# Weight products of a second attention moved into two layer norms, and the first attention's values product moved behind its logits

**Profile.** The page is one execution under the profiler, slowest core; times in us unless marked ns, Lnnn a source line. Parts: engine busy times, 40 slices in busy tenths (PEclk is TensorE's granted clock), DMA queues, the critical chain, the costliest instruction groups (busy, mean ns, idle before and its releaser), DMA issues.

```text
span 318.9 us, 5600 instructions
## 1 busy us (share of the span) xinstructions
PE 259.1 (81%) x2216; PEld 211.2 (66%) x2216; DVE 212.9 (67%) x502; ACT 97.7 (31%) x224; POOL 40.1 (13%) x77
## 2 busy tenths in 40 slices
PE   1067996998987899999999799797877699808496
PEld 1047885998976377778777688684655476508484
DVE  0769288439434287987989756938578446998841
ACT  0045033124541441111113453345402233857000
POOL 6042010013402000000000029143000000000000
PEclk9999996895899799999999999899999699956699
DMA  7933029400080000000000000000000000000001
GB/s 179 299 64 67 2 60 309 129 4 0 3 296 3 1 2 0 0 0 2 0 1 0 2 0 4 2 0 2 3 2 0 0 0 2 0 0 1 0 33 45
DMA packets 16148, 12.10 MB, mean 38 GB/s; under 512 B 4603, under 2 KB 15578, under 8 KB 16122
## 3 DMA queue, kind: packets, MB, share of 16 engines
q1 hardware_dynamic: 13864, 10.01, 11.4%
q10 hardware_dynamic: 2258, 1.73, 1.8%
HBM read 11.13 MB, written 0.61 MB: 37 GB/s over the span
## 4 chain that ended last, share of the span: by engine, by line
PE 60%; DVE 24%; ACT 5%; DMA 5%; issue 4%; ACTq 0%; DVEq 0%
PE bank L1603 50%; DMA sqr<-in_L_tok_ln_b 5%; PE bank L1699 3%; DVE part L1445 2%; PE bank L1598 2%; DVE st L976 2%; PE bank L1761 1%; PE bank L1678 1%; DVE keys_n L1490 1%; DVE big L1515 1%; ACT big L654 1%; DVE big L1439 1%; DVE xn L988 1%; DVE big L1297 1%; PE bank L1730 1%
## 5 line engine op out<-in xcount | busy, mean ns | idle before, releaser
L1603 PE MATMUL bank<-xT,big 128*128 128x296 f32 (+1 forms) x192 | 46.6, 397 | 0.0
L1603 PEld LDWEIGHTS bank<-xT,big 128*128 128x128 f32 x192 | 35.0, 196 | 9.6 <-issue 0.4
L1603 PE MATMUL bank<-xT,fT 128*128 128x296 f32 (+12 forms) x96 | 27.2, 448 | 2.4 <-DVE xT L1466 2.4
L1598 PE MATMUL bank<-ident,ones 128*128 128x128 f32 x112 | 20.5, 359 | 6.4 <-POOL queries_n L540 6.4
L1603 PEld LDWEIGHTS bank<-xT,fT 128*128 128x128 f32 x96 | 18.8, 208 | 9.8 <-issue 3.2
L1598 PEld LDWEIGHTS bank<-ident,ones 128*128 128x128 f32 x112 | 19.7, 270 | 7.3 <-POOL queries_n L540 6.4
L1603 PE MATMUL bank<-big,cur 128*128 128x256 f32 (+1 forms) x100 | 23.3, 381 | 0.7 <-DVE cur L1224 0.7
L772 ACT ACTIVATE cen<-bank 128x296 f32<-128x296 f32 x20 | 8.3, 418 | 46.4 <-PE bank L1603 40.7
L1603 PEld LDWEIGHTS bank<-big,cur 128*128 128x128 f32 (+1 forms) x100 | 18.0, 182 | 4.9 <-DVE cur L1224 1.5
L1445 DVE TENSOR_REDUCE part<-big 128x1 f32<-128x296 f32 (+2 forms) x18 | 13.1, 732 | 9.0 <-ACT big L893 9.0
L1237 DVE SCALAR_TENSOR_TENSOR h<-bank,route,h 128x256 f32<-128x256 f32 (+1 forms) x40 | 17.0, 478 | 2.8 <-PE bank L1603 2.8
(11 more groups left out here) (292 smaller groups left out, 503.6 us busy)
## 6 DMA issues: line engine op xcount, KB each, us to landing
big<-in_x SPq DMA_DIRECT2D x3, 576.0 KB, 9.9
big<-in_L_ffn_w_gate SPq DMA_DIRECT2D x2, 512.0 KB, 5.3
big<-in_L_ffn_w_up SPq DMA_DIRECT2D x2, 512.0 KB, 6.3
big<-in_L_ffn_w_down SPq DMA_DIRECT2D x1, 1024.0 KB, 8.6
big<-in_L_tok_lin_w SPq DMA_DIRECT2D x3, 256.0 KB, 10.5
small<-in_L_ffn_w_gate SPq DMA_DIRECT2D x1, 768.0 KB, 4.6
small<-in_L_ffn_w_up SPq DMA_DIRECT2D x1, 768.0 KB, 6.4
small<-in_L_ffn_w_down SPq DMA_DIRECT2D x1, 768.0 KB, 9.2
```

What stands on the lines that cost most here:

```text
L1598: pe.matmul(b[:, 0:P], ones[:, :], ident[:, :], start=True, stop=True)
L1603: ins = pe.matmul(out_, a_, b_, start=(n == 0), stop=(n == len(pairs) - 1))
```

**Starting point.**

| what | value |
|---|---|
| time, median of 2 runs | 322.41 us (320.19 to 324.63) |
| time of the profiled execution | 320.7 us |
| its span in the profile | 318.9 us |
| TensorE busy | 259.1 us (81%) |
| VectorE busy | 212.9 us (67%) |
| ScalarE busy | 97.7 us (31%) |
| GpSimd busy | 40.1 us (13%) |
| mean granted TensorE clock | 0.92 |

**Computes.**

```
h = patch_embedding(x)                                  # ends in a layer norm of its own
h = h + attn_0(layernorm(h), Wq, bq, Wkv, bkv, Wo, bo)
h = h + experts(layernorm(h), ...)
h = h + attn_1(layernorm(h), Wq, bq, Wk, Wv, bv, Wo, bo, Wlq, Wlk, Wlv, ...)
h = h + ffn_quantised(layernorm(h), ...)

attn_0:  q = x @ Wq.T + bq;  k, v = split(x @ Wkv.T + bkv)
         o = softmax(q @ k.T / 4) @ v;  out = o @ Wo.T + bo
attn_1:  q, k, v = projections of layernorm(x)
         three rounds: k, v = k @ Wlk.T + blk, v @ Wlv.T + blv, and
                       q grows by the output of the round
```

**Patch.** The matrices from which the powers are made, and the query bias, are now made on TensorE between the second and the third pair of tiles of the patch product, and VectorE stores them in the wait for the second tiles' root. Ahead of the first `turn`, TensorE turns only the weights q0 and o0, and makes both powers and the products `wc` "q" and 1; its idle matmuls there (`awake`) go from 6 to 2. The values product `v0` comes after the logits of both halves; VectorE takes all logits of half 0, sums its rows, takes all logits of half 1, then the values, then sums the rows of half 1. The weights v1 and o1, the products `wc` 2 and 3 and `cst` come after the first attention's projection, ahead of the third layer norm's `turn`, whose 6 idle matmuls go. VectorE waits for the last weights (`ffn_in`) where it first reads them instead of ahead of the experts. GpSimd's and SyncE's programs stay as they are.

```diff
-    for i in range(3):
+    for i in range(2):
         f.append((("y", i), "dve"))
-    for n in ("q0", "o0", "v1", "o1"):
-        f.append((("wT", n), "act"))
-    f.append((("wkvT",), "act"))
     f.append((("wl",), "dve"))
     f.append((("wn",), "dve"))
     f.append((("bl",), "dve"))
     f.append((("bq",), "act"))
+    f.append((("y", 2), "dve"))
+    f.extend((("wT", n), "act") for n in ("q0", "o0"))
+    f.append((("wkvT",), "act"))
+    f.extend((("pw", n), "act") for n in range(2))
+    f.extend((("wc", n), "act") for n in ("q", 1))
     for i in range(3):
         f.append((("xT", 0, i), "act"))
     f.append((("k0",), "dve"))
     for g in range(6):
         f.append((("q0", g), "act" if g % 2 else "dve"))
-    f.append((("v0",), "dve"))
     for u in range(2):
         f.extend((("S", u, j), "dve") for j in range(4))
-    f.extend((("pw", n), "act") for n in range(2))
-    f.extend((("wc", n), "act") for n in ("q", 1, 2, 3))
-    f.append((("cst",), "act"))
+    f.append((("v0",), "dve"))
     for u in range(2):
         f.extend((("PT", u, t), "act" if u == 0 or t % 2 == 0 else "dve") for t in range(RT))
         if u:
             f.append((("wo", 0, 0), "dve"))
         f.extend((("PV", u, g), "act") for g in range(2))
     f.extend((("wo", 0, j), "dve") for j in range(1, 3))
+    f.extend((("wT", n), "act") for n in ("v1", "o1"))
+    f.extend((("wc", n), "act") for n in (2, 3))
+    f.append((("cst",), "act"))
...
+            b = take(act, ("bq",))
+            empty(act.copy(bqh[:, :], b[:, 0:2 * NH]))
+            attn_weight("q0")
+            attn_weight("o0")
             b = take(act, ("wkvT",))
             empty(act.copy(wkvT.rearrange("p k n d -> p (k n d)"), b[:, 0:4 * HD]))
             root_of_tiles(2)
-            b = take(act, ("bq",))
-            empty(act.copy(bqh[:, :], b[:, 0:2 * NH]))
+            for n in range(2):
+                powers(n)
...
             inverse_root(P, slice(0, TT))
+            for n in ("q", 1):
+                composed_weights(n)
             turned(0)
...
             for j in range(4):
                 exps(0, j)
-            powers(0)
-            exps(1, 0)
-            powers(1)
-            exps(1, 1)
-            composed_weights("q")
-            exps(1, 2)
-            composed_weights(1)
-            exps(1, 3)
-            for n in (2, 3):
-                composed_weights(n)
-            constants()
+            for j in range(4):
+                exps(1, j)
...
+            attn_weight("v1")
+            attn_weight("o1")
+            composed_weights(2)
             inverse_root(P, slice(0, TT))
+            composed_weights(3)
+            constants()
             turned(1)
...
-                variance_given(ins)
+                variance_given(ins, small_matrices if j == 1 else None)
...
-            scores(0, 0)
-            scores(0, 1)
-            scores(0, 2)
-            row_sums(0, 0)
-            scores(0, 3)
-            for j in range(3):
-                row_sums(0, j + 1)
+            for j in range(4):
+                scores(0, j)
+            for j in range(4):
+                row_sums(0, j)
+            for j in range(4):
                 scores(1, j)
-            row_sums(1, 0)
-            scores(1, 3)
-            for j in range(1, 4):
+            values()
+            for j in range(4):
                 row_sums(1, j)
...
+                    dve.wait_ge(ffn_in, 48)
                     link(dve.tensor_reduce(bs[:, w, :], v, AX.X, ALU.max, apply_absolute_value=True))
...
+                if j == 1:
+                    pe.wait_ge(attn_w_in, 16 * N_ATTN_W)
+                    small_matrices()
...
+            attn_weight("q0")
+            attn_weight("o0")
...
+            q_, k_, v_, nk, nv = range(5)
+            emptied(pe, ("bl",))
+            for n in range(2):
+                if n:
+                    emptied(pe, ("pw", 0))
+                b = fill(("pw", n))
+                for m, (left, right) in enumerate(((nk, KEY_POWER[n]), (nv, (OWN, TWICE)[n]), (nv, (q_, INTO_Q[0])[n]))):
+                    ins = product(b[:, m * P:(m + 1) * P], [(wlT[:, left, :], wlT[:, right, :])])
+                full(ins)
...
+            composed_weights("q", "q1", q_)
+            composed_weights(1, "k1", KEY_POWER[0])
...
-            turn(0, 1, awake=6)
+            turn(0, 1, awake=2)
...
             for u in range(2):
                 attention_scores(u)
 
-            q_, k_, v_, nk, nv = range(5)
...
+            values_of_tokens()
             probs_turned(0)
             attention_values(0)
             probs_turned(1)
...
-            turn(1, 2, awake=6)
+            attn_weight("v1")
+            attn_weight("o1")
+            composed_weights(2, "k1", KEY_POWER[1])
+            emptied(pe, ("pw", 1))
+            composed_weights(3, "k1", KEY_POWER[2])
+            pe.wait_ge(q_bias_ready, 1)
+            blk, blv = bl[:, 3:4], bl[:, 2:3].to_broadcast([P, KD])
+            b = fill(("cst",))
+            product(b[:, 0:2], [(wlT[:, OWN, :], c_bv1)])
...
+            full(product(b[:, 13:15], [(wlT[:, q_, :], c_hbq1)]))
+            turn(1, 2)
```

More of the change, by code:

```diff
@@ L423, in build @@
         scales_in_use = sem("scales_in_use")
+        q_bias_ready = sem("q_bias_ready")
         def filled(eng, key):
@@ L655, in _, with attn_weight, powers, composed_weights @@
                                          ACT.Identity, scale=c_ln1w[:, k:k + 1], bias=c_ln1b[:, k:k + 1]))
+            def attn_weight(n):
+                b = take(act, ("wT", n))
+                empty(act.copy(wT[n].rearrange("p k o -> p (k o)"), b[:, :]))
+            def powers(n):
+                b = take(act, ("pw", n))
+                empty(act.copy(wlT[:, 5 + 3 * n:8 + 3 * n, :].rearrange("p m n -> p (m n)"), b[:, 0:3 * P]))
+            def composed_weights(n):
+                b = take(act, ("wc", n))
+                empty(act.mul(composed[n].rearrange("p k o -> p (k o)"), b[:, :], KSCALE))
             for j in range(2):
                 root_of_tiles(j)
-            for n in ("q0", "o0", "v1", "o1"):
-                b = take(act, ("wT", n))
-                empty(act.copy(wT[n].rearrange("p k o -> p (k o)"), b[:, :]))
+            b = take(act, ("bq",))
+            empty(act.copy(bqh[:, :], b[:, 0:2 * NH]))
+            attn_weight("q0")
+            attn_weight("o0")
             b = take(act, ("wkvT",))
@@ L711, in heads_out @@
                                b[:, 0:8 * T].rearrange("p (b i t) -> p b i t", b=4, i=2)))
[L713 to L719, removed]
             def constants():
@@ L1030, in _ @@
             dve.tensor_scalar(temps[:, 3, :], temps[:, 0, :], 1e-37, None, ALU.max).then_inc(temps_ready, 1)
+            dve.tensor_scalar(c_hbq1, c_bq1, KSCALE, None, ALU.mult).then_inc(q_bias_ready, 1)
             for g in range(2):
@@ L1040, in _, with small_matrices @@
             dve.tensor_copy(wl8[:, :, :, :], wl[:, :, :].unsqueeze(2).to_broadcast([HD, 3, NH, HD])).then_inc(wl8_ready, 1)
+            def small_matrices():
+                b = take(dve, ("wl",))
+                empty(dve.tensor_tensor(wlT[:, 0:4, :].rearrange("p m (h d) -> p m h d", h=NH),
+                                        b[:, :].rearrange("p (m h d) -> p m h d", m=4, h=NH),
+                                        head_of[:, :].unsqueeze(1).unsqueeze(3).to_broadcast([P, 4, NH, HD]), ALU.mult))
+                b = take(dve, ("wn",))
+                empty(dve.tensor_tensor(wlT[:, 4, :].rearrange("p (h d) -> p h d", h=NH), b[:, 0:P].rearrange("p (h d) -> p h d", h=NH),
+                                        head_of[:, :].unsqueeze(2).to_broadcast([P, NH, HD]), ALU.mult))
+                b = take(dve, ("bl",))
+                empty(dve.tensor_copy(bl[:, :], b[:, 0:4]))
             for j in range(3):
@@ L1066, in _ @@
             layer_norm(2, stats)
[L1068 to L1076, removed]
             dve.wait_ge(temps_rooted, 1)
@@ L1084, in _ @@
             for a in range(3):
-                dve.tensor_scalar(k_w[:, a, :], head_of[:, :], q_w[:, a:a + 1], None, ALU.mult)
-            dve.tensor_scalar(c_hbq1, c_bq1, KSCALE, None, ALU.mult).then_inc(scales_in_use, 1)
+                ins = dve.tensor_scalar(k_w[:, a, :], head_of[:, :], q_w[:, a:a + 1], None, ALU.mult)
+            ins.then_inc(scales_in_use, 1)
             link(dve.tensor_reduce(image_rows16[:, :, :], ident.rearrange("p (j s k) -> p s k j", j=4, s=2), AX.X, ALU.add))
@@ L1136, in _, with values @@
                                         bqh[:, ns].unsqueeze(2).unsqueeze(3).to_broadcast([P, 3, 4, T]), ALU.add))
[L1137 to L1145, removed]
-            scores(0, 0)
-            scores(0, 1)
-            scores(0, 2)
-            row_sums(0, 0)
-            scores(0, 3)
-            for j in range(3):
-                row_sums(0, j + 1)
+            def values():
+                b = take(dve, ("v0",))[:, 0:6 * HD].rearrange("p (u g d) -> p u g d", u=2, g=3)
```

(85 more changed lines are left out.)

**Outcome.** New time over old: 1.018, so slower.

The changed kernel took 327.27 us (median of 11 runs, 324.33 to 329.23), the kernel before 320.73 us (median of 10, 319.22 to 324.63). The ratio is 1.018, with a 95% interval of 1.0135 to 1.0226: slower by about 1.8% (it leaves out disturbed runs, so it isn't quite the ratio of the medians). The profiled execution of the changed kernel took 326.31 us, with a span of 324.6 us against 318.9 before.

A forecast was written before the change was run, and what follows sets the result against it. One chain through the first attention, logits to third layer norm, was taken to set the end. About 1 us earlier, 2.5 and near 2 lost, near 2 back: about 1.5 us over 320.7, so 322.0 us (317.0 to 327.5).

The forecast's parts named there:

- 16.3 us behind the first logits: First attention: transposes of probabilities start about 16.3 us after the first logits, against 16.1 us before, held by GpSimd.
- 11.5, 1.29 and four times 0.81 us: First attention: values come 11.5 us after the first logits, then GpSimd needs 1.29 us and four times 0.81 us.
- first logits come some 1 us earlier: First attention: logits start some 1 us earlier, as the values product no longer precedes them.
- The first layer norm was not held up: First layer norm: predicted to be held up a little, with no separate size given.
- 2.5 us on half clock at the transposes: First attention: TensorE idles some 10 us, then meets the transposes of probabilities at half clock, 2.5 us lost.
- about 2 us lost on the third layer norm: Third layer norm: moved products overfill TensorE's gap, near 2 us lost.
- 2 us back from transposes without waits and experts' logits at full clock: Third layer norm: transposes stop waiting tile by tile, experts' logits run at full clock, near 2 us back.
- 5.8 us in a gap of 3.2 us: Third layer norm: about 5.8 us of products stand in TensorE's gap of 3.2 us (101.06 to 104.28).
- ScalarE's copies: Slower case: low clock lasts through values' products, copies hold up both layer norms, about 330 us; slower by over 2%: 0.09.
- The sum: Whole kernel: all terms together make it about 1.5 us slower than the profiled 320.7 us.

**Why the change made the kernel slower, and where the prediction failed.**

The main cause of the outcome is the place of the first attention's values. GpSimd's program waits for them before it divides any probability, and the change put them behind all eight quarters of logits and four row sums on VectorE. So the first transposes of probabilities, which had waited for the weight products on TensorE, now waited for GpSimd instead: 16.40 us behind the first logits, 16.07 us before. More than 10 us of products left that place and nothing came of it. Even without a new wait not all of that was to be had: before the change GpSimd had divided half 0 at 80.10 us (79.29 and 0.81), so the transposes at 86.40 us could come 6.30 us earlier at most. With GpSimd's order alone altered (half 0 divided before the values are awaited) the transposes started 8.40 us behind the first logits, and the kernel took 320.2 us instead of 327.27 us; with the values put back ahead of the logits it took 321.88 us.

That explains why nothing was won. What was lost is for the most part in the third layer norm, where products that had been moved there no longer hid. The step from the last part of the projection to the experts' logits grew from 8.03 to 12.26 us, 4.23 of the 5.34 us lost up to the first expert. With these products put back ahead of the transposes that step took 8.04 us, and with the constants `cst` alone put back 8.37 us. What this is worth at the end is not shown: these two kernels took 325.41 and 325.11 us in four runs each, which overlap with those of the changed kernel, as 4.26 and 2.63 us went in their profiled executions to the step ahead of it, where the attention's values' product ran at half clock, in the first with a pause. Whether the edits bring that half clock stays open; with nothing but the load of the experts' weights started later it was there too.

Point by point:

- The prediction said that the transposes would start 16.3 us behind the first logits, held by GpSimd's wait for the values (its terms, 11.5, 1.29 and four times 0.81 us, add up to 16.0). Measured: 16.40 us. This held, and the kernel with GpSimd's order altered shows the mechanism.
- It let the first logits come some 1 us earlier. They came 0.98 us later (71.31 against 70.33), of which 0.53 us lie ahead of the patch product's first store. The first layer norm was not held up (-0.43 us for that step); but the q product had a pause of 1.84 us, and TensorE then waited 1.23 us for ScalarE's last part of q before the logits, a wait that the values product had filled. Neither was in the sum.
- It put 2.5 us on half clock at the transposes, behind TensorE's wait. The half clock was there, but ahead of the wait already: the clock fell between 70 and 72 us under the logits, in the kernel before as well (0.87 in that stretch, 0.50 from 72 us on). There it rose again between 80 and 82 us under the weight products, ahead of the transposes; in the changed kernel those products were gone. In the profiled execution the transposes took 3.34 us instead of 1.87, the clock then rose, and the whole step to the last part of the projection cost 0.58 us more. With `cst` alone put back, and with the load of the experts' weights started later, the half clock lasted through the values' product (4.17 us in both, not 2.27), and the step took 15.21 and 14.95 us, against 12.00 before. The size depends on when the clock rises.
- It put about 2 us lost on the third layer norm and 2 us back from transposes without waits and experts' logits at full clock, so nothing in all. This is the step that failed. The two steps from the last part of the projection to the first expert took 16.57 us, 12.59 before. The length of the products was about right, but 5.8 us in a gap of 3.2 us leave 2.6 and not 2: with GpSimd's order altered, where the clock stayed at 1.00 under them, the layer norm's step was longer by just that (10.63 us for 8.03). In the changed kernel weights and `wc` took 2.7 us (102.95 to 105.61), but `cst` took 4.3 us (105.61 to 109.87; 3.3 us before) as the clock fell under it, and the transposes behind it took 2.38 us at 0.50. The full clock for the experts' logits, the 2 us to come back, did not come: they took 3.34 us, against 3.59 before. With `cst` alone put back they took 2.32 us at 1.00, and the two steps 11.66 us. ScalarE's copies were not the cause: VectorE's normalisation started 5.76 us behind the last part of the projection, 5.42 before. Why the clock falls there stays open; in all four traces with `cst` ahead of them the experts' logits ran for the most part at 0.50, but in the kernel before too, where `cst` ran elsewhere.
- The sum was 1.5 us slower (its terms give 1.7), called no change at 322.0 us; it came to 5.3 us in the traces and 6.5 us between the medians, 327.27 us. The first logits were off by 2.0 us one way and the half clock in the profiled execution by 1.9 us the other; that these two cancelled is luck.

On the clock the Trainium skill, "TensorE: Matmul & The Clock Gate", Part 1, says that the throttled state is the default and activity releases it. The rows behind the wait agree with the release: the transposes at 87.71 us still ran at 0.50, and the granted clock was 1.00 again between 92 and 94 us. Both falls came with TensorE busy all the time by the profile (2.00 of 2.00 us between 70 and 72 us under the logits, and between 106 and 108 us under `cst`).

**What to carry to other kernels.**

Before work is taken from in front of a step, look at what else that step waits for, engine by engine and in program order: an in-order engine that waits for one input at the head of its program (GpSimd for the values) holds everything behind it, and a producer moved back on VectorE moves that wait. A gap in a timeline holds only as much work as it is long: the gap of 3.2 us that the third layer norm left on TensorE took 3 us of weights and products for 0.3 us, and the constants `cst` behind them, 3.1 us at full clock, made the step 2.3 us longer still, and 3.9 us where the clock fell. When an edit moves a load's trigger, look for what now runs under that load.

**What the runs showed of the hardware.**

A long load can make TensorE pause. In the changed kernel the q product stopped for 1.84 us at 61.15 us, while the experts' weights came in at 300 GB/s between 60 and 62 us; in the kernel before, that load had ended by 60 us and the q product had no pause; with the load moved behind the logits the pause was gone (q product 8.27 us in one piece). With the last weights loaded during the attention's values' product or just ahead of it, that product paused for 1.11 us in one kernel (the moved products put back ahead of the transposes) and for 3.74 us in another (the values' product put back ahead of the logits as well), each 124 matmuls into it. Not every load does it: in the kernel before, these weights came in under the same product (346 GB/s between 90 and 92 us), and it had no pause. The page of the profile lists a queue of kind "instruction" (17 packets, 0.28 MB in the changed kernel), which suggests that TensorE waited for its own program there; that was not shown. The Trainium skill, "Runtime: NRT & Kernel Launch", section "Instruction fetch mechanics", says that an engine's instructions are streamed in blocks of 256 by DMA and that the cost of crossing a block is mostly hidden; if these pauses are such crossings, it was not hidden here under a load (1.1 to 3.7 us).

The clock can fall while TensorE is busy, here right behind products with few rows or columns. With the small matrices between the patch product's second and third part, the third part took 2.82 us in the profiled execution of the changed kernel, but 4.50 us in that of the kernel with the values' product put back ahead of the logits, where the granted clock fell (start and end of the stretch, its length, busy us of PE, PEld, DVE, ACT and POOL with their instructions, granted clock, DMA share and GB/s):

```profile
44.00:46.00 2.00, 2.00 (x11) 1.50 (x12) 1.93 (x9) 0.56 (x3) 0.00 (x0) 0.79 0.00 0
46.00:48.00 2.00, 2.00 (x6) 1.16 (x5) 1.90 (x5) 0.00 (x0) 0.00 (x0) 0.50 0.00 0
```

The two kernels have the same instructions up to there, so this varies from execution to execution; in three of the seven kernels with the small matrices there the third part took over 4 us in the profiled execution. That the small products cause it was not tried. It fits with a median (327.27 us) somewhat above the changed kernel's profiled execution (326.31 us), but how often it happens was not measured.
